# Scores spread one step earlier, and one addition in place of six for a head's sums, in the twelve-head layers of a graph and expert network

## The chip, the cores and the metric

The kernel runs on one core of one Trainium2 chip, as one program from the inputs in device memory to the output. The metric is the device time of one execution in microseconds. The median of three executions of the kernel before is 2973.8 us (2970.6 to 2978.53). One further execution was recorded by the profiler: it took 2971.53 us, and the span from its first to its last instruction is 2969.9 us.

## The reference

1250 nodes with 768 features and 20000 edges pass through three graph attention layers, a mixture of experts, two more graph attention layers and a second mixture of experts. The change touches the first two layers, which have twelve heads of width 64:

```python
def _gat_layer(x, W, attn_l, attn_r, bias, src, dst, num_heads, head_dim, use_elu):
    z = (x @ W).reshape(N, num_heads, head_dim)
    el = jnp.sum(z * attn_l, axis=-1)
    er = jnp.sum(z * attn_r, axis=-1)
    e = jax.nn.leaky_relu(el[src] + er[dst], NEG_SLOPE)
    m = jax.ops.segment_max(e, dst, num_segments=N)
    ex = jnp.exp(e - m[dst])
    denom = jax.ops.segment_sum(ex, dst, num_segments=N)
    alpha = ex / denom[dst]
    msg = alpha[:, :, None] * z[src]
    out = jax.ops.segment_sum(msg, dst, num_segments=N)
    out = out + z
    out = out + bias.reshape(1, num_heads, head_dim)
    if use_elu:
        out = jax.nn.elu(out)
    return out.reshape(N, num_heads * head_dim)
x = _gat_layer(node_features, W0, al0, ar0, b0, src, dst, 12, 64, True)
x = _gat_layer(x, W1, al1, ar1, b1, src, dst, 12, 64, True)
x = _gat_layer(x, W2, al2, ar2, b2, src, dst, 1, 768, False)
```

## The kernel before, in words

The edges are turned once into a dense table of counts (`edge_counts`, target columns by source tiles) and a table that is very negative where there is no edge (`no_edge_bias`, called MB). After that a layer is dense work. The 1250 nodes are ten tiles of 125 rows (T = 10, HT = 5, P = 125). In the code `L.batched` means a layer of twelve heads (`layers[0]` and `layers[1]`, called the first and the second layer below). Every engine has its own program; the order inside an engine is the written one, and engines meet at counting semaphores only.

**Projection of a layer.** For each tile t the engines do this in a ring. VectorE prepares the input (`prep(t)`: L1909, L1911, an exponential of ScalarE at L1520, L1913 in the second layer). TensorE transposes it (L1095), ScalarE copies the transpose, TensorE multiplies by the weights (`project(t)`, L1106, two column halves of six products; each fp32 product stands as two instructions in the trace), ScalarE copies both halves into z (`keep`, L1549), and VectorE forms the two scores per head (`score(t)`: two rounds of a product at L1945 and a sum at L1949, into `elr`). In the first layer this ring runs together with the building of the edge table.

**Between projection and heads (the handover).** The score of each source node has to stand on every partition as a row. TensorE makes such a row by a product with the identity: `spread_el` (L1178) for head 0, in three groups (tiles 0 to 3, 4 to 7, 8 and 9), from which VectorE takes the row maxima of head 0 in ten tiles per group (`max_part(g, tiles)`, L2009). `spread_scores` (L1221) does it for the target scores of head 0 and the source scores of head 1, ten tiles each. ScalarE copies those rows out (`copy_scores`, L1602 and L1603). Then TensorE transposes all scores (L1244), ScalarE copies them (L1611) and a DMA on SP's queue stores them (L678), from where later heads load their rows. TensorE opens four banks (`open_blocks`, L1311) once the rows are copied (`row1_sb`) and VectorE has the maxima of head 0 (`r_first`, set by L2076). With the banks open, ScalarE starts the blocks of head 0 (L1663).

**Heads.** A head is twenty blocks of 125 by 625 (half by source tile). Per block ScalarE does a relu (L1663), TensorE adds a row (L1327 in the first half of head 0, otherwise L1329), ScalarE takes the exponential (L1671, into one of four buffers), VectorE multiplies by the counts (`weights`, L2138), and TensorE sums over sources (L1341). VectorE also forms the row maxima for later heads (`max_tile`, L2038, 125 by 1250, ten per head). When a half of a head is summed, ScalarE copies the sums (L1681), TensorE turns them back (L1350), and VectorE finishes the half in three steps at fixed blocks (`finish_step`): the divisor (L2153), its reciprocal (L2158), and step 2. For the first half step 2 is one product from PSUM into a buffer (L2162). For the second half it is an addition of that buffer to z (L2165) and five fused products and additions of 64 columns from PSUM (L2168). The second half of head h is finished at blocks 7, 8 and 9 of head h + 1.

## Time and profile before

| | |
|---|---|
| median of three executions | 2973.8 us (2970.6 to 2978.53) |
| the profiled execution, and its span | 2971.53 us, 2969.9 us |
| PE (matmul) busy | 2693.4 us, 91% |
| DVE (VectorE) busy | 1778.6 us, 60% |
| ACT (ScalarE) busy | 1144.1 us, 39% |
| heads of the first and second layer | about 269 to 664 us, and 781 to 1172 us of the span |

The busy shares are means over stages that have different limits. The page also has a chain that ended last, followed back from the end; its longest entries are L1294 and L1106 of PE. In the stages that the change touches, the limits are better read from the busy time of each engine in a stretch and from the instructions in order of time.

A row in order of time reads: start in us, length in us, engine, line, operation, what it writes and reads with shape, count, and in brackets how long the engine stood idle before it and who ended that. TensorE's granted clock is a share of 2.4 GHz; 0.50 is the 1.2 GHz level.

### The profile page before, as it was taken

How to read it: one execution, taken by the hardware profiler on the slowest of the kernel's cores; microseconds unless marked ns; L12 is line 12 of the kernel's file. 1: busy time of each engine (PE TensorE's matmuls, PEld its weight loads, DVE VectorE, ACT ScalarE, POOL GpSimd, SP SyncE). 2: the span in 40 equal slices, each digit the busy share in tenths (PEclk: the TensorE clock that was granted, in tenths of full speed). 3: DMA queues.
4: the chain of work that ended last, by engine and by line, in shares of the span. 5: the costliest groups of instructions: out<-in, count | busy, mean ns of one | idle time of the engine just before them, and what ended most of it. 6: DMA issues, size and time to landing. Idle time of an engine off the chain costs nothing.

```text
span 2969.9 us, 38289 instructions
## 1 busy us (share of the span) xinstructions
PE 2693.4 (91%) x11765; PEld 1760.3 (59%) x11766; DVE 1778.6 (60%) x3595; ACT 1144.1 (39%) x1921; POOL 233.0 (8%) x316
## 2 busy tenths in 40 slices
PE   6998999999899998989689699789999899996996
PEld 4666555545555554656567344578887555565775
DVE  7887999966899996574411344686542334733111
ACT  1213999982499997220134111121111221201111
POOL 0000100100000100000011200000000000001332
PEclk9998999999999999999799899899999999997998
DMA  3000110010010101001355411112313110125655
GB/s 102 21 16 20 37 50 35 35 57 0 20 52 35 42 35 48 0 29 64 127 205 195 142 65 56 63 55 88 104 35 134 42 41 14 45 93 163 162 122 141
DMA packets 74212, 207.29 MB, mean 70 GB/s; under 512 B 11302, under 2 KB 24048, under 8 KB 71588
## 3 DMA queue, kind: packets, MB, share of 16 engines
q1 hardware_dynamic: 51189, 137.22, 12.8%
q0 software_dynamic: 15200, 49.29, 6.5%
q10 hardware_dynamic: 7700, 19.20, 1.8%
q8 instruction: 70, 1.15, 0.2%
q14 instruction: 53, 0.43, 0.0%
HBM read 153.93 MB, written 54.49 MB: 70 GB/s over the span
## 4 chain that ended last, share of the span: by engine, by line
PE 42%; DMA 6%; DVE 5%; issue 2%; ACT 1%; POOL 0%; ACTq 0%; SPq 0%; DVEq 0%; POOLq 0%
PE psum L1294 17%; PE psum L1106 11%; PE psum L1459 4%; PE psum L1468 4%; PE psum L1261 2%; DVE arena L1935 1%; DMA xn_rows<-arena 1%; DMA arena<-xn_rows,arena 1%; DVE arena L2125 1%; PE psum L1428 1%; PE psum L1394 1%; DMA arena<-y_rows,arena 1%; DMA arena<-raw 1%; PE psum L1095 0%; DMA arena<-in_L_w 0%
## 5 line engine op out<-in xcount | busy, mean ns | idle before, releaser
L1106 PE MATMUL psum<-arena 128*125 128x384 f32 (+1 forms) x1776 | 640.0, 518 | 4.4 <-ACT arena L1549 4.3
L1341 PE MATMUL psum<-arena 125*65 125x313 f32 (+1 forms) x1920 | 549.0, 426 | 1.6 <-DVE arena L2138 1.0
L1294 PE MATMUL psum<-arena 125*125 125x256 f32 (+3 forms) x2040 | 510.7, 411 | 4.8 <-DVE arena L2196 4.2
L1106 PEld LDWEIGHTS psum<-arena 128*125 128x125 f32 x1776 | 330.8, 189 | 282.6 <-issue 112.3
L1294 PEld LDWEIGHTS psum<-arena 125*125 125x125 f32 x2040 | 381.7, 188 | 123.7 <-DVE arena L2196 4.5
L2138 DVE SCALAR_TENSOR_TENSOR arena<-arena,edge_counts 125x625 f32<-125x625 f32 x480 | 378.9, 814 | 46.0 <-ACT arena L1671 46.0
L1341 PEld LDWEIGHTS psum<-arena 125*65 125x65 f32 x1920 | 260.5, 137 | 194.7 <-DVE arena L2138 10.2
L1671 ACT ACTIVATE arena<-psum,el 125x625 f32<-125x625 f32 x480 | 354.0, 780 | 52.9 <-PE psum L1327 19.9
L2038 DVE CUSTOM_DVE_ANT_0 arena<-arena,no_edge_bias 125x1250 bf16<-125x1250 f32 x250 | 365.1, 1460 | 12.8 <-ACT arena L1603 5.8
L1663 ACT ACTIVATE psum<-arena,el 125x625 f32<-125x625 f32 x480 | 357.2, 783 | 1.1 <-PE psum L1311 1.1
L1329 PE MATMUL psum<-row_parts,row_ones 128*125 128x313 bf16 (+1 forms) x920 | 211.0, 312 | 22.5 <-ACT psum L1663 8.9
L1935 DVE CUSTOM_DVE_ANT_0 arena<-arena 125x512 bf16<-125x512 f32 (+1 forms) x120 | 93.8, 782 | 192.7 <-ACT arena L1549 179.1
L1650 ACT ACTIVATE arena<-arena,el 125x625 f32<-125x625 f32 x120 | 97.5, 817 | 278.5 <-DVE arena L2125 278.4
L1459 PE MATMUL psum<-arena 128*128 128x128 f32 x1416 | 178.1, 287 | 13.8 <-issue 12.7
L1459 PEld LDWEIGHTS psum<-arena 128*128 128x128 f32 x1416 | 174.9, 202 | 23.2 <-issue 14.6
L1549 ACT ACTIVATE arena<-psum 125x384 f32 (+3 forms) x120 | 62.4, 524 | 315.6 <-PE psum L1106 311.6
L1329 PEld LDWEIGHTS psum<-row_parts,row_ones 128*125 128x125 bf16 x920 | 99.0, 135 | 140.2 <-ACT psum L1663 119.2
L1468 PE MATMUL psum<-arena 128*128 128x384 f32 x472 | 165.5, 498 | 14.6 <-ACT arena L1771 13.2
L2487 DVE TENSOR_TENSOR arena<-psum,arena 128x384 f32<-128x384 f32 x48 | 24.5, 553 | 194.7 <-POOLq L612 111.5
L1468 PEld LDWEIGHTS psum<-arena 128*128 128x128 f32 x472 | 87.2, 193 | 74.5 <-issue 25.3
L2180 DVE TENSOR_SCALAR small<-psum 125x1 f32<-125x1 f32 x60 | 9.3, 156 | 203.0 <-PE psum L1294 183.7
L1520 ACT ACTIVATE arena<-arena 125x768 f32<-125x768 f32 (+1 forms) x30 | 36.0, 1198 | 233.1 <-DVE arena L1880 155.7
(259 smaller groups left out, 2619.6 us busy)
## 6 DMA issues: line engine op xcount, KB each, us to landing
arena<-el_rows SPq DMA_DIRECT2D x45, 610.4 KB
arena<-in_L_ffn_W SPq DMA_DIRECT2D x16, 1152.0 KB, 8.6
arena<-in_L_w SPq DMA_DIRECT2D x16, 768.0 KB, 6.5
raw<-arena POOLq DMA_DIRECT2D x38, 250.0 KB, 3.1
y_rows<-arena SPq DMA_DIRECT2D x23, 384.0 KB, 2.6
arena<-raw SPq DMA_DIRECT2D x8, 1000.0 KB
arena<-in_x SPq DMA_DIRECT2D x20, 375.0 KB
xn_rows<-arena ACTq DMA_DIRECT2D x20, 375.0 KB
```

The lines of the kernel that those rows point to most:

```text
L1106: ins = e.matmul(bank[0:P, 0:w], L.xt[u][:, k, :], L.w_sb[:, k, at:at + w], start=(k == 0), stop=(k == L.KT - 1))
L1294: ins = e.matmul(banks[2 + 2 * (j % 2) + c][0:P, 0:w], Ph[half][:, s, d * P:(d + 1) * P], (L.zh[u] if L.spill else L.z)[:, s, at:at + w], ...
L1329: ins = e.matmul(o[:, at:to], row_ones[:, :], row_parts[u][:, half * HALF + at:half * HALF + to], start=False, stop=True, skip_group_check ...
L1341: ins = e.matmul(o, L.z[:, s, h, :], Ph[half][:, s, at:to], start=(s == 0), stop=(s == T - 1))
L1459: ins = e.matmul(banks[6][:, ci * ST:(ci + 1) * ST], M.w1s[u][:, k, ci * 128:(ci + 1) * 128], M.xgt[:, k, :], start=(k == 0), stop=(k == C ...
L1468: ins = e.matmul(banks[2 + c][:, 0:C // 2], M.ht[:, ci, :], M.w2s[u][:, ci, c * (C // 2):(c + 1) * (C // 2)], start=(ci == 0), stop=(ci == ...
L1650: e.activation(L.e[j % 2], L.m[j % 2], ACT.Exp, bias=L.el2[:, s, bass.ds(h, 1)]).then_inc(L.e_ready, 1)
L1663: e.activation(block_exponents(j), L.erb[u][:, half * HALF:(half + 1) * HALF], ACT.Relu, bias=L.el8[:, s, bass.ds(h, 1)], scale=1.0 - SLOP ...
L1671: e.activation(L.ex[j % 4], block_exponents(j), ACT.Exp, bias=L.el2[:, s, bass.ds(h, 1)]).then_inc(L.e_ready, 1)
L1935: ins = e.tensor_tensor_reduce(L.sjunk[:, 0:L.D], zt, L.al_b[r][:, h, :], 1.0, 0.0, ALU.mult, ALU.add, L.elr[:, t, r * L.H + h:r * L.H + h ...
L2038: st.add(e.tensor_tensor_reduce(L.junk, L.elb[u], MB[:, t, :], 1.0, -3.0e38, ALU.add, ALU.max, mx[:, t:t + 1]))
L2138: e.scalar_tensor_tensor(out=Ph[half][:, s, :], in0=L.ex[j % 4], scalar=2.0, in1=counts, op0=ALU.min, op1=ALU.mult).then_inc(L.p_ready, 1)
```

## The change

Four things are changed, in the twelve-head layers alone.

1. `spread_scores` now stands directly behind the last `project`, and waits only for the scores of nine tiles. It spreads both rows for tiles 0 to 7 (16 products). The group of tiles 8 and 9 of `spread_el` follows, and then the new `spread_last_scores` with tiles 8 and 9 of both rows (4 products). ScalarE copies four wide pieces after the first part and two narrow ones after the second. The buffer `prod` of the scores moves to another place, since the copied rows now land where it was while it is in use.
2. In the second layer VectorE takes nine of the ten tiles of `max_part(0)` in three portions ahead of `score(5)`, `score(6)` and `score(7)`, where it took all ten behind `score(7)`. For this TensorE's first group of `spread_el` stands ahead of the transposes for tile 6, not tile 7's projection, and the last four rounds of VectorE's loop are written out.
3. The finish of a head has a step 3. Step 2 of either half is one product from PSUM into its half of `scaled_sums`, and step 3 adds both halves to z by one addition of ten pieces of 64. Step 3 stands at block 10 of the next head.
4. Behind the last head step 3 follows step 2 directly.

```diff
@@ TensorE
-                spread_el(range(8, T))
+                spread_el(range(8, T))
+                spread_last_scores()
...
+            def spread_scores():
+
+                e.wait_ge(L.z_ready, L.since["z_ready"] + RING + NC * T)
+                e.wait_ge(L.scored, L.since["scored"] + 2 + T - 1)
+                for t in range(8):
+                    spread(1, t, banks[t // 4], t % 4 * P)
+                for t in range(8):
+                    ins = spread(L.H, t, banks[2 + t // 4], t % 4 * P)
+                ins.then_inc(L.r_spread, 1)
+
+            def spread_last_scores():
+
+                for n, column in enumerate((1, L.H)):
+                    for t in (8, 9):
+                        ins = spread(column, t, banks[4], (2 * n + t - 8) * P)
+                ins.then_inc(L.r_spread, 1)
+                e.wait_ge(L.row1_sb, L.since["row1_sb"] + 1)
@@ ScalarE
-                copy_scores(0, L.erb[0], banks[2:4])
-                copy_scores(1, L.elb[1], banks[0:2])
+                rows = L.elb[1], L.erb[0]
+                e.wait_ge(L.r_spread, L.since["r_spread"] + 1)
+                for n, o in enumerate(rows):
+                    for g in range(2):
+                        ins = e.activation(o[:, 4 * g * P:4 * (g + 1) * P], banks[2 * n + g][0:P, 0:4 * P], ACT.Copy)
+                ins.then_inc(L.row1_sb, 1)
+                e.wait_ge(L.r_spread, L.since["r_spread"] + 2)
+                for n, o in enumerate(rows):
+                    ins = e.activation(o[:, 8 * P:N], banks[4][0:P, 2 * n * P:2 * (n + 1) * P], ACT.Copy)
+                ins.then_inc(L.row1_sb, 1)
@@ VectorE
+        FIRST_PART = {5: range(0, 3), 6: range(3, 6), 7: range(6, 9), T - 2: range(9, T)}
...
+                for t in range(4, T - 2):
+                    prep(t + 2, t % 2, t // 2 + 1)
+                    if t > 4:
+                        max_part(0, FIRST_PART[t])
+                    score(t, t % 2)
...
-            max_part(0, range(T))
+            max_part(0, FIRST_PART[T - 2] if L is layers[1] else range(T))
             score(T - 2, 0)
             max_part(1, range(T))
             score(T - 1, 1)
@@ VectorE, finish_step
-                o = L.og[0][:, 0:HT * 64].rearrange("p (t f) -> p t f", t=HT)
-                if half == 0:
-                    e.tensor_tensor(o, sums[:, :, 0:64], rd.rearrange("p (t o) -> p t o", o=1).to_broadcast([P, HT, 64]),
-                                    ALU.mult).then_inc(L.out_done, 1)
+                if step == 2:
+                    e.tensor_tensor(L.scaled_sums[:, half * HT:(half + 1) * HT, :], sums[:, :, 0:64],
+                                    rd.rearrange("p (t o) -> p t o", o=1).to_broadcast([P, HT, 64]), ALU.mult).then_inc(L.out_done, 1)
                     return
-                st.add(e.tensor_tensor(L.z[:, 0:HT, h, 0:64], o, L.z[:, 0:HT, h, 0:64], ALU.add))
-                for d in range(HT):
-                    zh = L.z[:, half * HT + d, h, 0:64]
-                    ins = e.scalar_tensor_tensor(out=zh, in0=sums[:, d, 0:64], scalar=rd[:, d:d + 1], in1=zh, op0=ALU.mult, op1=ALU.add)
-                ins.then_inc(L.out_done, 1)
+                e.wait_ge(L.out_done, L.since["out_done"] + 2 + 2 * h + 2)
+                zh = L.z[:, :, h, 0:64]
+                st.add(e.tensor_tensor(zh, L.scaled_sums, zh, ALU.add))
...
-                    if not first and 0 <= j - FINISH_AT_BLOCK < 3:
+                    if not first and 0 <= j - FINISH_AT_BLOCK < 4:
                         finish_step(h - 1, 1, j - FINISH_AT_BLOCK)
```

TensorE around the end of the second layer's projection, before. L1106 is `project`, L1178 `spread_el`, L1221 `spread_scores`, L1244 the transposes of the scores.

```order
L1178 MATMUL psum<-ident,elr 125x125 x4
L1095 MATMUL psum<-ident,arena 128x125 x6
L1106 MATMUL psum<-arena 125x384 x12
L1095 MATMUL psum<-ident,arena 128x125 x6
L1106 MATMUL psum<-arena 125x384 x12
L1178 MATMUL psum<-ident,elr 125x125 x4
L1106 MATMUL psum<-arena 125x384 x12
L1178 MATMUL psum<-ident,elr 125x125 x2
L1221 MATMUL psum<-ident,elr 125x125 x20
L1244 MATMUL psum<-ident,elr 24x125 x10
```

The same place now. L1109 is `project`, L1205 `spread_el`, L1180 the products of `spread_scores` and `spread_last_scores`, L1259 the transposes.

```order
L1098 MATMUL psum<-ident,arena 128x125 x6
L1109 MATMUL psum<-arena 125x384 x12
L1205 MATMUL psum<-ident,elr 125x125 x4
L1109 MATMUL psum<-arena 125x384 x12
L1180 MATMUL psum<-ident,elr 125x125 x16
L1205 MATMUL psum<-ident,elr 125x125 x2
L1180 MATMUL psum<-ident,elr 125x125 x4
L1259 MATMUL psum<-ident,elr 24x125 x10
```

Sixteen of the twenty products have moved ahead of the last group of `spread_el`, which waits for the last score. The number of products is the same.

VectorE in the second layer, from the preparation of tile 8 to the score of tile 6, before: L1909 to L1913 are `prep`, L1945 and L1949 `score`. These rows lie in a loop, so registers are set between them.

```order
L1909 TENSOR_TENSOR arena<-arena 125x768
L76 REGISTER_ALU
L1911 TENSOR_SCALAR arena<-arena 125x768
L1913 SCALAR_TENSOR_TENSOR arena<-arena 125x768
L1928 ISA
L1945 ISA
L1945 TENSOR_TENSOR arena<-arena 125x768
```

The same place now: L1929 to L1933 are `prep`, L2013 is `max_part`, L1965 the product of `score`.

```order
L1929 TENSOR_TENSOR arena<-arena 125x768
L1931 TENSOR_SCALAR arena<-arena 125x768
L1933 SCALAR_TENSOR_TENSOR arena<-arena 125x768
L2013 ISA arena,small<-psum,no_edge_bias 125x500
L2013 ISA small 125x1
L2013 ISA arena,small<-psum,no_edge_bias 125x500
L2013 ISA small 125x1
L2013 ISA arena,small<-psum,no_edge_bias 125x500
L2013 ISA small 125x1
L1965 TENSOR_TENSOR arena<-arena 125x768
```

Three maxima now stand between the preparation and the score, and nothing is set in between.

VectorE at the finish of head 0, in head 1 of the first layer, at blocks 9 and 10, before. L2158 is the reciprocal of step 1, L2138 `weights`, L2165 and L2168 step 2, L2038 `max_tile`.

```order
L2158 RECIPROCAL small<-small 125x5
L2050 SCALAR_TENSOR_TENSOR small<-small 125x10
L2138 SCALAR_TENSOR_TENSOR arena<-arena,edge_counts 125x625
L2165 TENSOR_TENSOR arena<-arena 125x5x64
L2168 SCALAR_TENSOR_TENSOR arena<-psum,small,arena 125x64 x5
L2038 ISA arena,small<-arena,no_edge_bias 125x1250
L2038 ISA small 125x1
L2138 SCALAR_TENSOR_TENSOR arena<-arena,edge_counts 125x625 x2
```

The same place now: L2183 is the reciprocal, L2163 `weights`, L2186 step 2, L2191 step 3, L2063 `max_tile`.

```order
L2183 RECIPROCAL small<-small 125x5
L2075 SCALAR_TENSOR_TENSOR small<-small 125x10
L2163 SCALAR_TENSOR_TENSOR arena<-arena,edge_counts 125x625
L2186 TENSOR_TENSOR arena<-psum,small 125x320
L2063 ISA arena,small<-arena,no_edge_bias 125x1250
L2063 ISA small 125x1
L2163 SCALAR_TENSOR_TENSOR arena<-arena,edge_counts 125x625
L2191 TENSOR_TENSOR arena<-arena 125x10x64
L2163 SCALAR_TENSOR_TENSOR arena<-arena,edge_counts 125x625
```

Six operations at block 9 have become one, and one wider operation stands behind the maximum and the weights of block 10.

## Rows read from the trace of the kernel before

**Rows 1.** Busy time by engine while maxima run, first layer; then clock and DMA share.

```profile
347.12:630.00 282.88, 272.44 (x1181) 148.36 (x1180) 275.08 (x479) 268.29 (x406) 31.05 (x36) 1.00 0.09 36
```

**Rows 2.** Groups by line, eight heads of the first layer: busy, mean | idle before.

```profile
L2138 DVE SCALAR_TENSOR_TENSOR arena<-arena,edge_counts 125x625 f32<-125x625 f32 x160 | 126.7, 816 | 0.0
...
L1671 ACT ACTIVATE arena<-psum,el 125x625 f32<-125x625 f32 x161 | 118.9, 780 | 13.6 <-DVE arena L2138 7.0 <-PE psum L1329 3.6
```

**Rows 3.** VectorE in order of time: finishes in the first and second layer.

```profile
627.08 0.48 DVE L2162 TENSOR_TENSOR arena<-psum,small 125x320 f32<-125x320 f32 x1
...
657.30 0.49 DVE L2162 TENSOR_TENSOR arena<-psum,small 125x320 f32<-125x320 f32 x1
...
902.05 0.48 DVE L2165 TENSOR_TENSOR arena<-arena 125x320 f32 x1
...
933.63 0.48 DVE L2165 TENSOR_TENSOR arena<-arena 125x320 f32 x1
...
934.03 1.04 DVE L2168 SCALAR_TENSOR_TENSOR arena<-psum,small,arena 125x64 f32 x5
...
934.99 1.45 DVE L2038 CUSTOM_DVE_ANT_0 arena<-arena,no_edge_bias 125x1250 bf16<-125x1250 f32 x1
```

**Rows 4.** All engines in order of time: handover of the first layer.

```profile
252.85 0.49 ACT L1549 ACTIVATE arena<-psum 125x384 f32<-125x384 f32 x1 [3.38 <-PE psum L1106]
...
259.31 0.78 PE L1178 MATMUL psum<-ident,elr 125*125 125x125 f32 x2 [6.34 <-DVE elr L1949]
...
259.88 6.24 PE L1221 MATMUL psum<-ident,elr 125*125 125x125 f32 x40
...
263.93 0.17 DVE L2076 TENSOR_TENSOR small<-small 125x10 f32<-125x10 f32 x1
...
264.41 1.07 ACT L1602 ACTIVATE arena<-psum 125x500 f32<-125x500 f32 x2 [11.07 <-PE psum L1221]
...
268.21 1.03 PE L1311 MATMUL psum<-row_ones 128*125 128x512 bf16 x4
...
269.33 1.49 ACT L1663 ACTIVATE psum<-arena,el 125x625 f32<-125x625 f32 x2 [0.55 <-PE psum L1311]
```

**Rows 5.** VectorE groups by line, tiles 5 to 7 of the second layer.

```profile
L1945 DVE TENSOR_TENSOR arena<-arena 125x768 f32<-125x768 f32 x8 | 7.7, 958 | 3.5 <-ACT arena L1549 3.4
```

**Rows 6.** All engines in order of time: handover of the second layer.

```profile
750.21 0.68 DVE L2009 CUSTOM_DVE_ANT_0 arena<-psum,no_edge_bias 125x500 bf16<-125x500 f32 x1 [0.34 <-DVE elr L1949]
...
750.82 0.67 DVE L2009 CUSTOM_DVE_ANT_0 arena<-psum,no_edge_bias 125x500 bf16<-125x500 f32 x1
...
753.98 7.91 PE L1106 MATMUL psum<-arena 128*125 128x384 f32 x24
...
756.39 0.96 DVE L1945 TENSOR_TENSOR arena<-arena 125x768 f32<-125x768 f32 x1
...
761.98 0.49 ACT L1549 ACTIVATE arena<-psum 125x384 f32<-125x384 f32 x1 [3.38 <-PE psum L1106]
...
770.65 0.78 PE L1178 MATMUL psum<-ident,elr 125*125 125x125 f32 x2 [8.54 <-DVE elr L1949]
...
771.22 6.55 PE L1221 MATMUL psum<-ident,elr 125*125 125x125 f32 x40
...
775.26 0.17 DVE L2076 TENSOR_TENSOR small<-small 125x10 f32<-125x10 f32 x1
...
780.98 1.49 ACT L1663 ACTIVATE psum<-arena,el 125x625 f32<-125x625 f32 x2 [0.55 <-PE psum L1311]
```

**Rows 7.** Clock of TensorE in two stretches: third column from the right.

```profile
256.00:260.00 4.00, 0.69 (x3) 0.69 (x4) 3.64 (x7) 0.00 (x0) 0.00 (x0) 0.57 0.00 0
...
270.00:274.00 4.00, 3.74 (x20) 3.77 (x20) 0.00 (x0) 1.79 (x4) 1.38 (x4) 0.57 0.22 71
```

**Rows 8.** TensorE's first block rows in head 0, first and second layer.

```profile
270.26 4.49 PE L1327 MATMUL psum<-ident,small 125*125 125x125 f32 x24 [0.91 <-ACT psum L1663]
...
781.91 2.85 PE L1327 MATMUL psum<-ident,small 125*125 125x125 f32 x24 [0.91 <-ACT psum L1663]
```

More of the change, by code:

```diff
@@ L1203, in gat_tensor @@
             else:
-                with e.Fori(1 if L.late else 0, HT - 2) as i:
+                with e.Fori(1 if L.late else 0, HT - 3 if L.batched else HT - 2) as i:
                     for u in range(2):
                         both(2 * i + u, u, False)
+                if L.batched:
+                    both(4, 0, False)
+                    spread_el(range(0, 4))
+                    both(5, 1, False)
                 both(T - 4, 0, False)
-                spread_el(range(0, 4))
+                if not L.batched:
+                    spread_el(range(0, 4))
                 both(T - 3, 1, False)
@@ L2010, in max_part @@
                                                   ALU.add, ALU.max, part[g][:, t:t + 1]))
+            if not L.late and L is not layers[0]:
+                prep(0, 0, 0)
+                prep(1, 1, 0)
+            if L is layers[0]:
+                prepare_with_graph()
+            elif L.batched:
+                with e.Fori(0, HT - 3) as i:
+                    st.enter(i, 6 + (8 if L.prep == "ln" else 2))
+                    for u in range(2):
+                        prep(2 * i + 2 + u, u, i + 1)
+                        score(2 * i + u, u)
+                    st.leave(HT - 3)
+                for t in range(4, T - 2):
[3 more added lines that the diff above has]
+                    score(t, t % 2)
+            else:
+                for t in range(T - 2):
+                    prep(t + 2, t % 2, t // 2 + 1)
+                    score(t, t % 2)
             if not L.batched and L.inner is not None:
                 e.memset(L.z_ones, 1.0).then_inc(L.ones, 1)
-            max_part(0, range(T))
+            max_part(0, FIRST_PART[T - 2] if L is layers[1] else range(T))
             score(T - 2, 0)
```

57 lines of the change are left out of this document (15 added, 42 removed).

## The prediction

> **What bounds the kernel now.** I read the table of busy time first and set it aside: 91% for PE and 60% for DVE are means over stages with other limits. The change touches the heads of two layers and the handover before them, so I read those stretches alone.
>
> Busy time by stretch comes first. Over 283 us of heads in the first layer VectorE is busy 275.1 us, ScalarE 268.3 us and TensorE 272.4 us [rows 1]. All three look full, so the question is which one the others wait for. The groups by line answer it: over eight heads VectorE's weights (L2138) stood idle 0.0 us before 160 instructions, while ScalarE's exponentials (L1671) waited 13.6 us, 7.0 of it for VectorE [rows 2]. VectorE sets the pace while row maxima run beside the blocks. From one L2165 to that of the next head is 933.63 - 902.05 = 31.58 us [rows 3]. The last head of a layer, which forms no maxima, shows where the others would stop it: 657.30 - 627.08 = 30.22 us [rows 3]. So VectorE may become faster by up to 1.36 us a head before another engine is the bound.
>
> Then the instructions in order of time through the two handovers. In the first layer z is complete at 252.85 + 0.49 = 253.34, but TensorE stands idle 6.34 us until VectorE has the last score at 259.31 [rows 4]. Only then do 40 instructions of L1221 spread the rows (6.24 us), ScalarE waits 11.07 us for them, copies, and the banks open at 268.21. VectorE had head 0's maxima (L2076) at 263.93 + 0.17 = 264.10. The chain that ends last is therefore score, spread, copy, open; ScalarE's first relu of head 0 starts at 269.33, 1.12 us behind the start of the opening [rows 4]. The second layer has the same chain: idle 8.54 us until 770.65, spread 6.55 us, L2076 finished at 775.43, relu at 780.98 [rows 6].
>
> **Spreading earlier, first layer.** The 16 products of the first part are 32 of the 40 instructions, so 6.24 x 32/40 = 5.0 us [rows 4]. They can start at 253.4, behind z and the ninth score, and end at 258.4, before the last score at 259.31, so they delay nothing. ScalarE's four wide copies cost 1.07/2 = 0.535 us each, 2.1 us, and end near 260.6. Tiles 8 and 9 of head 0 then take about 0.6 us, the last four products 8/40 x 6.24 = 1.25 us, to about 261.2. Two narrow copies are at most 0.54 each, to 262.3. Transposes and their first copy are two to three steps of that size, so all of this is ready near 263.3. What is late next is VectorE: it is not moved in this layer, so its maxima stay at 264.10. Banks open there, and the relu follows at 264.10 + 0.05 + 1.12 = 265.3 in place of 269.33: **4.1 us**. Behind the moved products in TensorE's queue stands only the last group of `spread_el`; it would be late if the spreads took over 5.9 us. If the cover is gone, each us that the copies need past 263.3 takes from the gain only after 0.8 us. The DMA of the scores on SP's queue moves with this chain, and is needed a head later.
>
> **Second layer: nine maxima moved into the projection.** A maximum steps by 750.82 - 750.21 = 0.61 us [rows 6]; a portion of three costs 1.8 us. They are put where VectorE waits for z. Over tiles 4 to 7 that wait was 3.4 us for the four scores together, 0.85 us each [rows 5]. The written-out rounds drop the register work of a loop; the 0.34 us that VectorE stood idle at the loop's end before L2009 is the nearest row [rows 6]. So a portion overruns by about 1.8 - 0.85 - 0.34 = 0.6 us, 1.8 us for three. TensorE needs each prepared tile only when a 7.91 us projection is done [rows 6], and this takes most of the overrun; I take 0.6 us of lateness for the last projection, from one portion. Bounds: 0 and 1.8 us.
>
> Now VectorE meets score 8 with one maximum instead of ten ahead. Before, score 8 began at 756.39, though its z was copied about when the last projection began, at 753.98. With the lateness it begins at 754.6, 1.8 us sooner. From there to the last score is one unbroken run of 770.65 - 756.39 = 14.26 us [rows 6], so the last score is ready at 768.9, and the maxima at 775.43 - 1.8 = 773.6. The spreads start at 763.1, take 6.55 x 32/40 = 5.2 us, to 768.3, again just before the last score; the copies and the last products end near 771.6, transposes about 1 us later. VectorE is again what is late last: relu at 773.6 + 1.17 = 774.8 instead of 780.98, **6.2 us**. If the portions do not fit at all and the last score stays at 770.65, it is 775.43 + 1.17 = 776.6, 4.4 us. If they fit fully it is 6.8 us.
>
> **Finishing a head.** Before, step 2 of the second half held VectorE from 933.63 to 934.99, 1.36 us [rows 3]. Now it is one product from PSUM; L2162 shows the same length as the 320 column addition, 0.48 us, and that addition let the next start after 934.03 - 933.63 = 0.40 us. The new addition has 640 columns. No row shows one. 320 columns last 0.48 us [rows 3] and 768 last 0.96 [rows 6], 1.07 ns a column, so 640 last 0.82 us, and with the same overlap of 0.08 us hold the engine 0.74. Together 1.14, a gain of 0.22 us a head. Without any overlap they hold it 0.48 + 0.82 = 1.30, a gain of 0.06; at 1.07 ns a column with no fixed part the addition is 0.68, a gain of 0.28. I take 0.22, as both kinds of row are near. The Trainium skill, "VectorE: DVE Perf Modes", section "The TRN2 errata", has (N + 151)/0.96 ns for an fp32 tensor_tensor; it would make the 640 columns 0.82 us, as an estimate, and by it the sum is the same.
>
> The gain counts in heads 1 to 9 of both layers, where VectorE sets the pace: 18 x 0.22 = **4.0 us** (1.1 to 5.0). In heads 10 and 11 fewer or no maxima run, and VectorE has time anyway. Behind the last head the steps are in a row: 0.48 + 0.82 against 0.40 + 1.04, which I cost at nothing. Step 3 adds a wait on VectorE's own product of a block earlier; queued behind it are the weights of block 11, for which TensorE and ScalarE wait, but the product is over by then. PSUM is given back to TensorE sooner, which nothing waits for.
>
> **Sum.** 4.1 + 6.2 + 4.0 = 14.3 us. From the profiled 2971.53 that gives 2957.2; the median of the runs is 2.3 us above it, and medians are what is compared, so 2973.8 - 14.3 = **2959.5 us**.
>
> **The clock.** After the idle stretch TensorE's granted clock is 0.57 of full in 256 to 260, and it is 0.57 again in 270 to 274 [rows 7]: mixtures of the 1.2 and the 2.4 GHz level. The first rows of head 0 took 4.49 us for two blocks in the first layer and 2.85 us in the second [rows 8], 1.64 us apart, and five such pairs make the half head. The idle stretch shrinks to fractions of a us ahead of the spreads. If the clock then stays at 2.4 GHz, the first layer gains some three pairs, 3 x 1.64 = 4.9 us, less what VectorE's maxima hide, about 4. If the low stretch merely falls elsewhere, the second layer may lose as much. I take nothing. The Trainium skill, "TensorE: Matmul & The Clock Gate", section "Part 1: The HAM clock gate", says that the low clock is the default and activity releases it. The trace agrees on the fall after the idle stretch. By that rule the first of these two cases is the one to expect, and the sum would be about 4 us larger.
>
> **Rivals.**
> - *The clock stays up* in the first half of head 0: 14.3 + 4 = 18.3, 2955.5 us. For it: rows 7 and 8. Against it: the second layer had the longer idle stretch and the faster first rows.
> - *Step 3 gives nothing in the heads*: it stands behind a maximum (1.45 us) and the weights of block 10, and holds back block 11 just there. 10.3 us are left, 2963.5 us. Against it: four buffers lie between ScalarE and VectorE, and block 9 is lighter by 1 us.
> - *The portions overrun*: 4.4 in the second layer, and a low clock costs 2 in its head 0: 4.1 + 2.4 + 4.0 = 10.5, 2963.3 us.
> - *Slower*: the same burst at block 10 stalls ScalarE, and ScalarE cannot make it good, since its own floor of 30.2 is near 31.6. The burst is 1.45 + 0.8 + 0.74 = 3.0 us without a result for two blocks. It decides from 10.3/20 = 0.5 us a head on; at 1.2 us a head for 20 heads it costs 24, less 10.3: 13.7 slower, 2987.5 us.
> - *It does nothing at the handover*, because the copies or transposes end later than the maxima by the whole gain: 4.0 us, 2969.8. Against it: ScalarE's 11.07 us of waiting is what the copies can move into.
>
> **How the numbers follow.** Forecast 0.48, clock up 0.15, nothing in the heads 0.12, portions overrun 0.12, slower 0.04, nothing at the handover 0.04; 0.05 is for shifts in later stages of either sign. A change of under 0.3% (8.9 us) is about what these runs cannot tell from none. Faster by more than that: the first two nearly whole and most of the next two, 0.83. Same: 0.13. Slower: 0.04. The low end takes the clock case and the upper ends of the terms: 6.8 + 5.0 + 4.1 + 4 = 20, and 2.5 us for the scatter of the runs: 2951. The high end takes the low ends, 4.1 + 4.4 + 1.1 = 9.6, and 3 us of scatter: 2967.5.
>
> **What would show it.** TensorE's new spreads should begin within 0.3 us of the last copy of z in both layers. The first relu should come about 1.2 us behind the head's first maxima, near 265.3 and 774.8 less the 4 us gained before. The distance of two finishes should fall from 31.58 to about 31.36, with VectorE's wait before the weights still near 0. The 640 column addition should last 0.82 us. If relu follows ScalarE's copies instead, the order of what is late is wrong; if the distance stays at 31.5, VectorE was not the bound, or the step stands badly.

## The result, and where the time went

| | before | changed |
|---|---|---|
| median of six executions each | 2973.89 us (2970.6 to 2979.25) | 2959.32 us (2955.99 to 2966.27) |
| profiled execution, span | 2971.53, 2969.9 us | 2955.99, 2954.3 us |
| DVE busy | 1778.6 us | 1778.5 us |

The ratio is 0.9953, with a 95% interval of 0.9941 to 0.9964: 10.7 to 17.5 us faster, 14.6 by the medians. The forecast was 14.3 us. The sum came out, but not by its terms. To see this I took marks from each trace, and all distances run from the start of one to the start of the next: the last copy of z, the first relu of head 0, the product of step 2 for the first half of head 0, of head 10 and of head 11, and then the next layer's last copy of z. The rows below add up to 15.6 us, what the span fell by. The stretches left out, from the start to the first layer's z, from head 10 to head 11, and behind the second layer's head 11, changed by at most 0.12 us each.

| stretch (us) | before | changed | gain | forecast |
|---|---|---|---|---|
| last z to first relu, first layer | 16.48 | 12.26 | 4.2 | 4.1 |
| relu to first half of head 0 | 45.66 | 42.72 | 2.9 | 0 (clock) |
| head 0 to head 10 | 312.09 | 312.05 | 0.0 | 2.0 |
| head 11 to last z of the second layer | 104.68 | 104.80 | -0.1 | -0.6 |
| last z to first relu, second layer | 19.00 | 11.97 | 7.0 | 6.8 |
| relu to first half of head 0 | 42.02 | 40.35 | 1.7 | 0 (clock) |
| head 0 to head 10 | 311.98 | 312.07 | -0.1 | 2.0 |

So the handovers gave 11 us, the new finish gave nothing between head 0 and head 10, and 4.6 us lie in the first halves of head 0, where the forecast had seen TensorE's clock as a risk. The experiments below show that these 4.6 us come and go without the change.

The line of busy time of the changed kernel's page is nearly that of before:

```profile
PE 2676.6 (91%) x11765; PEld 1746.2 (59%) x11766; DVE 1778.5 (60%) x3499; ACT 1143.4 (39%) x1921; POOL 238.5 (8%) x316
```

DVE is the number to see: its busy time fell by 0.1 us, where the finish alone should have taken off about 4.

Handover of the first layer, changed kernel, all engines in order of time (start, length, engine, line, what; in brackets the idle time ahead):

```profile
252.97 0.49 ACT L1564 ACTIVATE arena<-psum 125x384 f32<-125x384 f32 x1 [3.38 <-PE psum L1109]
...
253.51 3.75 PE L1180 MATMUL psum<-ident,elr 125*125 125x125 f32 x32 [0.64 <-ACT arena L1564]
...
259.43 0.48 PE L1205 MATMUL psum<-ident,elr 125*125 125x125 f32 x2 [1.95 <-DVE elr L1969]
...
263.78 0.17 DVE L2101 TENSOR_TENSOR small<-small 125x10 f32<-125x10 f32 x1
...
264.09 1.05 PE L1326 MATMUL psum<-row_ones 128*125 128x512 bf16 x4 [0.74 <-DVE small L2101]
...
265.23 1.49 ACT L1683 ACTIVATE psum<-arena,el 125x625 f32<-125x625 f32 x2 [1.44 <-PE psum L1326]
```

The 32 spread instructions start 0.05 us behind the copy of z and last 3.75 us, not 5.0: in [rows 4] they ran after the idle stretch, partly at the low clock. They then wait for the last score, as before, but only two plus eight instructions are left behind it. The opening of the banks waited for VectorE's L2101, which sets the relu to 265.23; the forecast had 265.3.

The same in the second layer, to be held against [rows 6]:

```profile
746.92 0.96 DVE L1965 TENSOR_TENSOR arena<-arena 125x768 f32<-125x768 f32 x1 [2.59 <-ACT arena L1564]
747.01 7.91 PE L1109 MATMUL psum<-arena 128*125 128x384 f32 x24
...
755.56 3.75 PE L1180 MATMUL psum<-ident,elr 125*125 125x125 f32 x32 [0.64 <-ACT arena L1564]
...
761.18 0.48 PE L1205 MATMUL psum<-ident,elr 125*125 125x125 f32 x2 [1.65 <-DVE elr L1969]
...
765.52 0.17 DVE L2101 TENSOR_TENSOR small<-small 125x10 f32<-125x10 f32 x1
...
765.84 1.05 PE L1326 MATMUL psum<-row_ones 128*125 128x512 bf16 x4 [1.74 <-DVE small L2101]
...
766.98 1.49 ACT L1683 ACTIVATE psum<-arena,el 125x625 f32<-125x625 f32 x2 [2.47 <-PE psum L1326]
```

Score 8 now starts 0.09 us ahead of the last projection, where it stood 756.39 - 753.98 = 2.41 us behind it [rows 6], and VectorE even waited 2.59 us for its z: the portions fit. From there to the relu it is VectorE's chain again. z itself came only 0.12 us later, where 0.6 was set down for the portions; over all profiles this stretch takes 104.3 to 105.7 us, so 0.12 can't be told from nothing.

The heads are where the forecast missed. VectorE and GpSimd at the finish of a head in the second layer, changed kernel:

```profile
949.24 0.49 DVE L2186 TENSOR_TENSOR arena<-psum,small 125x320 f32<-125x320 f32 x1
...
949.64 1.45 DVE L2063 CUSTOM_DVE_ANT_0 arena<-arena,no_edge_bias 125x1250 bf16<-125x1250 f32 x1
...
949.82 1.42 POOL L882 CAST arena<-arena 10x125 bf16<-10x125 f32 x1 [27.55 <-ACT arena L1659]
...
951.01 0.88 DVE L2163 SCALAR_TENSOR_TENSOR arena<-arena,edge_counts 125x625 f32<-125x625 f32 x1
951.31 0.87 POOL L884 TENSOR_TENSOR arena<-arena 10x125 f32<-10x125 f32 x1
...
951.82 1.04 DVE L2191 TENSOR_TENSOR arena<-arena 125x640 f32 x1
...
952.24 0.76 POOL L886 CAST arena<-arena 10x125 bf16<-10x125 f32 x1
...
952.79 0.88 DVE L2163 SCALAR_TENSOR_TENSOR arena<-arena,edge_counts 125x625 f32<-125x625 f32 x1
...
953.09 0.85 POOL L888 TENSOR_TENSOR arena<-arena 10x125 bf16<-10x125 f32 x1
953.59 1.66 DVE L2063 CUSTOM_DVE_ANT_0 arena<-arena,no_edge_bias 125x1250 bf16<-125x1250 f32 x1
...
955.18 1.52 DVE L2163 SCALAR_TENSOR_TENSOR arena<-arena,edge_counts 125x625 f32<-125x625 f32 x2
```

And what stands in the kernel before around the last three [rows 3]:

```profile
934.21 0.28 POOL L879 CAST arena<-arena 10x125 bf16<-10x125 f32 x1 [28.26 <-ACT arena L1639]
934.57 0.40 POOL L881 TENSOR_TENSOR arena<-arena 10x125 f32<-10x125 f32 x1
...
935.03 1.56 POOL L883 CAST arena<-arena 10x125 bf16<-10x125 f32 x1
...
936.37 1.81 DVE L2138 SCALAR_TENSOR_TENSOR arena<-arena,edge_counts 125x625 f32<-125x625 f32 x2
...
938.10 1.45 DVE L2038 CUSTOM_DVE_ANT_0 arena<-arena,no_edge_bias 125x1250 bf16<-125x1250 f32 x1
```

GpSimd splits each head's rows into parts by four small operations, which ScalarE's copy of the row releases. Before, the first two ran while VectorE did its five products from PSUM, and took 0.28 and 0.40 us. Now VectorE does an operation with two operands in SBUF at that moment, and the rest of the burst meets more of them: the addition lasts 1.04 us, a maximum 1.66 for 1.45. From the start of step 2 to the same point (step 2, two maxima, two weights) it is 939.48 - 933.63 = 5.85 us before (939.48 is 1.38 behind the second maximum's start) and 955.18 - 949.24 = 5.94 now. Groups by line over ten heads of the first layer (busy, mean ns | idle before), changed kernel and then before:

```profile
L2063 DVE CUSTOM_DVE_ANT_0 arena<-arena,no_edge_bias 125x1250 bf16<-125x1250 f32 x94 | 138.5, 1473 | 1.3
...
L882 POOL CAST arena<-arena 10x125 bf16<-10x125 f32 x10 | 11.7, 1172 | 270.5 <-ACT arena L1659 270.5
...
L2191 DVE TENSOR_TENSOR arena<-arena 125x640 f32 x8 | 8.3, 1032 | 0.0
```

```profile
L2038 DVE CUSTOM_DVE_ANT_0 arena<-arena,no_edge_bias 125x1250 bf16<-125x1250 f32 x94 | 137.1, 1458 | 1.3
...
L879 POOL CAST arena<-arena 10x125 bf16<-10x125 f32 x10 | 2.9, 289 | 275.4 <-ACT arena L1639 275.4
```

That GpSimd is the cause was at this point a reading of the trace. It needed experiments.

### The profile page after: what moved, and what is told of

Read it like the earlier page. It is cut to its first block, busy times and chain, and to the rows that moved or that the text cites. A ratio compares the mean times of both kernels' runs of the same rounds, so it can differ in the third digit from the quotient of the medians.

```text
span 2954.3 us, 38105 instructions
## 1 busy us (share of the span) xinstructions
PE 2676.6 (91%) x11765; PEld 1746.2 (59%) x11766; DVE 1778.5 (60%) x3499; ACT 1143.4 (39%) x1921; POOL 238.5 (8%) x316
## 4 chain that ended last, share of the span: by engine, by line
PE 42%; DMA 6%; DVE 6%; issue 2%; ACT 1%; POOL 0%; ACTq 0%; DVEq 0%; SPq 0%; POOLq 0%
PE psum L1309 17%; PE psum L1109 11%; PE psum L1474 4%; PE psum L1483 4%; PE psum L1276 2%; DMA arena<-xn_rows,arena 2%; DVE arena L1955 1%; DMA xn_rows<-arena 1%; PE psum L1443 1%; DVE arena L2150 1%; PE psum L1409 1%; DMA arena<-raw 1%; DMA arena<-y_rows,arena 1%; PE psum L1098 1%; DMA out_x<-arena 0%
## 5 line engine op out<-in xcount | busy, mean ns | idle before, releaser
L1109 PE MATMUL psum<-arena 128*125 128x384 f32 (+1 forms) x1776 | 638.7, 517 | 4.8 <-ACT arena L1564 4.5
L1109 PEld LDWEIGHTS psum<-arena 128*125 128x125 f32 x1776 | 330.2, 189 | 282.2 <-issue 111.0
L2163 DVE SCALAR_TENSOR_TENSOR arena<-arena,edge_counts 125x625 f32<-125x625 f32 x480 | 379.6, 812 | 38.2 <-ACT arena L1691 38.2
L2063 DVE CUSTOM_DVE_ANT_0 arena<-arena,no_edge_bias 125x1250 bf16<-125x1250 f32 x250 | 368.1, 1472 | 8.1 <-DMA arena<-el_rows 4.8
L1474 PE MATMUL psum<-arena 128*128 128x128 f32 x1416 | 173.8, 283 | 13.3 <-issue 12.2
L1474 PEld LDWEIGHTS psum<-arena 128*128 128x128 f32 x1416 | 170.8, 198 | 22.8 <-issue 14.3
```

What stands on the lines that cost most here:

```text
L1109: ins = e.matmul(bank[0:P, 0:w], L.xt[u][:, k, :], L.w_sb[:, k, at:at + w], start=(k == 0), stop=(k == L.KT - 1))
L1474: ins = e.matmul(banks[6][:, ci * ST:(ci + 1) * ST], M.w1s[u][:, k, ci * 128:(ci + 1) * 128], M.xgt[:, k, :], start=(k == 0), stop=(k == C ...
L2063: st.add(e.tensor_tensor_reduce(L.junk, L.elb[u], MB[:, t, :], 1.0, -3.0e38, ALU.add, ALU.max, mx[:, t:t + 1]))
L2163: e.scalar_tensor_tensor(out=Ph[half][:, s, :], in0=L.ex[j % 4], scalar=2.0, in1=counts, op0=ALU.min, op1=ALU.mult).then_inc(L.p_ready, 1)
```

## The experiments

There are three sets (e1 to e4, e5 to e8, e9 to e11), each on one chip, and each is compared with runs of the kernel before on that chip. The label of a run stands in bold. Distances between marks are given as (first layer, second layer).

**e1_spread: the earlier spreading alone.** The changed kernel with the finish and the maxima as before.

```diff
 both(T - 1, 1, True)
+if L.batched:
+    spread_scores()
 spread_el(range(8, T))
+if L.batched:
+    spread_last_scores()
```

> The early spreading alone, in both layers; the order of the maxima and the finish of a head stay as before. If the handover and the clock carry the whole gain: the first layer gives 4.1 us up to the first relu of head 0 and some 3 us more in the first half of head 0, as in the changed kernel; the second layer gives only 775.43 + 1.17 - 780.98 = 4.4 us plus about 0.4 for the faster products, and about 1.7 us in head 0. Sum 13.5 us, some 2960. If the narrower finish carried part of the gain, this run must stay short of that by the 4 us of the finish: about 2964.

Measured 2966.73 us against 2974.02, ratio 0.9974 (0.9961 to 0.9986). Last z to relu (12.25, 14.74): gains of 4.2 and 4.3 us. The heads did not move (312.10, 311.94). The expected time was missed both ways, 2960 and 2964, since the first halves of head 0 took (48.41, 43.63): slower than before, with the same early spreading that stood ahead of (42.72, 40.35) in the changed kernel.

**e2_finish: the new finish alone.**

```diff
-if not first and 0 <= j - FINISH_AT_BLOCK < 3:
+if not first and 0 <= j - FINISH_AT_BLOCK < 4:
     finish_step(h - 1, 1, j - FINISH_AT_BLOCK)   # steps 2 and 3 as in the change
```

> The new finish of a head alone, on the kernel before. Theory one (VectorE saves 0.22 us a head on its own, but the wide addition of two operands in SBUF collides with GpSimd's four operations, which before ran beside the five products from PSUM): the distance of finishes over eight heads of the first layer stays at 253.0 us within 0.4, the time stays within 1 us of before. Rival (the finish helps, and something in the early spreading ate it in the changed kernel): eight heads take 251.3 us and the kernel is 4 us faster, 2970.

Measured 2971.68 us, ratio 0.9985 (0.9975 to 0.9996). Head 0 to head 10 is (312.09, 312.12), against (312.09, 311.98): the finish gives nothing in the heads. In its profile the first half of head 0 was fast (42.71, 40.35), although up to there the kernel does what before does in (45.66, 42.02). That was a second sign that the clock's part is not the change's. The time was expected within 1 us of before; the median is 2.3 us below it (2974.02), and the interval, 1.2 to 7.4 us, leaves out none. In the profile no stretch with a finish in it is shorter beyond the scatter of profiles, so where the timed executions gain this is not shown.

**e3_no_pool_old and e4_no_pool_new: without GpSimd's four operations**, for heads 2 to 11, in the kernel before and in the changed one. Only GpSimd's signals are left, so later heads work with rows that are not theirs.

```diff
 # part_rows, GpSimd
+if h >= 2:
+    e.sem_inc(row_step, 3)
+    e.sem_inc(L.parted, 1)
+    continue
```

> The kernel before, without GpSimd's four operations for heads 2 to 11 of both layers (the rows of earlier heads are stored again, so the row values are not those of the reference). Under theory one the old finish loses something too without cover: VectorE's operations beside GpSimd lengthen the eight heads by perhaps 0.5 us each; they come to about 249 us. Rival (ScalarE or TensorE sets the pace): 253.0 stays.

> The changed kernel, also without GpSimd's four operations for heads 2 to 11 of both layers. Under theory one the 640 column addition lasts 0.82 us in every head instead of 1.03, and eight heads take 8 x 0.22 = 1.8 us less than in the run without these operations and with the old finish. Rival (the finish gains nothing because ScalarE sets the pace): the two runs have the same distance.

Head 0 to head 10 is (308.79, 308.77) with the old finish and (306.70, 306.71) with the new one: 2.09 us, or 0.23 a head over nine heads. That is the forecast's 0.22. In both layers each of these nine distances is shorter by 0.22 to 0.24 us (mostly 31.06 for 31.29), and the one to head 10, where the forecast had no gain, is the same. GpSimd's operations cost the old finish 312.09 - 308.79 = 3.3 us, and the new one 312.05 - 306.70 = 5.35. The same place of the changed kernel without them (L2190 is step 2, L2195 the addition, L2167 the weights, L2067 the maximum):

```profile
949.54 0.48 DVE L2190 TENSOR_TENSOR arena<-psum,small 125x320 f32<-125x320 f32 x1
949.94 1.45 DVE L2067 CUSTOM_DVE_ANT_0 arena<-arena,no_edge_bias 125x1250 bf16<-125x1250 f32 x1
...
951.32 0.80 DVE L2167 SCALAR_TENSOR_TENSOR arena<-arena,edge_counts 125x625 f32<-125x625 f32 x1
952.03 0.82 DVE L2195 TENSOR_TENSOR arena<-arena 125x640 f32 x1
952.77 0.80 DVE L2167 SCALAR_TENSOR_TENSOR arena<-arena,edge_counts 125x625 f32<-125x625 f32 x1
953.49 1.45 DVE L2067 CUSTOM_DVE_ANT_0 arena<-arena,no_edge_bias 125x1250 bf16<-125x1250 f32 x1
...
954.87 1.52 DVE L2167 SCALAR_TENSOR_TENSOR arena<-arena,edge_counts 125x625 f32<-125x625 f32 x2
```

The addition lasts 0.82 us and holds VectorE for 952.77 - 952.03 = 0.74, both as forecast. The stretch from step 2 to the second pair of weights is 5.33 us, against 5.94 with GpSimd. So it is GpSimd's operations that take the gain of the finish.

**e5_old_finish: everything but the finish**, and **e6_after_again: the changed kernel unaltered**, on another chip.

```diff
-if not first and 0 <= j - FINISH_AT_BLOCK < 4:
+if not first and 0 <= j - FINISH_AT_BLOCK < 3:
     finish_step(h - 1, 1, j - FINISH_AT_BLOCK)   # step 2 as before, no step 3
```

> The changed kernel with the finish of a head as before, so with the early spreading and the portions of maxima alone. By the first runs the new finish moves the heads by nothing (312.05 against 312.09 us), so this one should be as fast as the changed kernel, within 1.5 us, at about 2960, with the second layer's first relu at the same distance of 12.0 us behind z. Rival: outside the profiler the finish does gain its 4 us, and this run is at 2963 to 2964.

> The changed kernel again, unaltered, for a second profile and for times on the same chip as the run with the old finish. If the 4.6 us gained in the first halves of head 0 (42.7 and 40.4 us from relu to finish, against 45.7 and 42.0) belong to the change, they come again within 0.3 us. If they are a matter of when TensorE's clock happens to fall, the two distances come out anywhere between 40.3 and 48.4 us, as over the four runs so far.

Before had 2971.08 us there. e5: 2963.4, ratio 0.9970 (0.9958 to 0.9982). e6: 2960.73, ratio 0.9967 (0.9955 to 0.9979), 10.4 us by the medians. Heads (312.09, 311.92) and (312.06, 312.02): again no difference. z to relu of the second layer is 12.07 us in e5, as expected. Its median is 2.7 us above that of e6, more than the 1.5 expected and inside the rival's 2963 to 2964. Its seven executions run from 2954.27 to 2966.46 and the two intervals overlap, so the runs can't tell e5 from e6. But they do not show either that the new finish is worth nothing outside the profiler: e2 and e5 both leave room for some 2 us. What did differ between two profiles of the very same kernel is the first half of head 0 in the first layer: 42.72 us in the first, 48.38 in e6. Stretches of the changed kernel's first profile, then of e6 (TensorE's granted clock is third from the right):

```profile
256.00:260.00 4.00, 2.05 (x19) 1.86 (x18) 3.76 (x7) 2.02 (x4) 0.00 (x0) 1.00 0.00 0
260.00:264.00 4.00, 3.35 (x18) 2.10 (x16) 3.83 (x23) 2.06 (x5) 0.00 (x0) 0.57 0.00 0
264.00:268.00 4.00, 3.00 (x22) 2.42 (x23) 2.14 (x6) 1.87 (x4) 0.88 (x3) 1.00 0.25 61
268.00:272.00 4.00, 1.73 (x17) 1.54 (x15) 2.08 (x2) 3.92 (x5) 0.49 (x2) 1.00 0.32 126
```

```profile
256.00:260.00 4.00, 2.05 (x19) 1.86 (x18) 3.86 (x6) 2.03 (x4) 0.00 (x0) 1.00 0.00 0
260.00:264.00 4.00, 2.44 (x20) 1.78 (x20) 3.79 (x24) 1.94 (x5) 0.00 (x0) 1.00 0.02 5
264.00:268.00 4.00, 2.58 (x12) 2.00 (x13) 2.49 (x8) 1.68 (x3) 0.52 (x2) 0.77 0.27 81
268.00:272.00 4.00, 3.95 (x19) 3.67 (x18) 0.35 (x1) 2.07 (x2) 0.85 (x3) 0.50 0.26 102
```

Up to 260 the two are alike, and TensorE did the same. Then both have a low stretch, but not at the same place. In the first it is 260 to 264 (0.57), behind the copies of z, where VectorE's maxima are what is waited for and cover it, and from 264 the clock is full again but for part of 276 to 284 (0.65, 0.92). In e6 it is full up to 264 and low from there to past 284 (0.77, four stretches at 0.50, 0.67), in the first blocks of head 0, where nothing covers it.

In the second layer e6 repeats the first profile: 40.35 us both times, at full clock. There the proof is another: e8 below has the same instructions as the changed kernel up to there and took 45.45 us, and e2, with the handover of before, took 40.35.

**e7_keep_busy: the kernel before with TensorE's idle stretch filled** by products whose result nothing uses.

```diff
 both(T - 1, 1, True)
+if L.batched:
+    keep_busy(34)   # 24 behind project(T - 1, 1) in the first layer
 spread_el(range(8, T))
```

> The kernel before, with discarded products that fill TensorE's idle stretch before the last score in both layers (24 and 34 products into two free banks, about 5.6 and 8.0 us at the 2.4 GHz level). If the idle stretch lowers the clock: the 40 instructions of the spreads take 4.7 us instead of 6.2 and 6.5, the relu comes 1.5 and 1.8 us sooner, and with a clock that stays up head 0's first half takes 42.7 and 40.4 us; 3.3 to 8 us in all, 2966 to 2970. If the clock does not depend on that stretch, nothing changes and it is within 1 us of before.

The first filling of the idle stretch, and its end:

```profile
252.60 5.40 PE L1120 MATMUL psum<-ident,elr 125*125 125x125 f32 x48
...
259.32 0.48 PE L1185 MATMUL psum<-ident,elr 125*125 125x125 f32 x2 [1.10 <-DVE elr L1958]
```

The 40 spread instructions behind it lasted 4.53 us, against 6.24 and 6.55, and z to relu fell by 2.0 and 2.3 us (14.52, 16.72). The granted clock is 1.00 from 256 to 264, where it was 0.57 before. So the low clock did cost about 2 us at each handover of the kernel before. But head 0 took (44.34, 44.42), not the 42.7 and 40.4 expected, and within what other runs show. Measured 2967.94 us against 2971.08, ratio 0.9994 (0.9984 to 1.0003): 3.1 us by the medians, but the interval holds none, so the clock alone is not shown to be worth anything in the time.

**e8_no_add: the addition cut to one element** for heads 1 to 10, all else as changed; nearly all of the addition is left out.

```diff
-st.add(e.tensor_tensor(zh, L.scaled_sums, zh, ALU.add))
+if h is None or (isinstance(h, int) and h in (0, L.H - 1)):
+    st.add(e.tensor_tensor(zh, L.scaled_sums, zh, ALU.add))
+else:
+    st.add(e.tensor_tensor(zh[:, 0:1, 0:1], L.scaled_sums[:, 0:1, 0:1], zh[:, 0:1, 0:1], ALU.add))
```

> The changed kernel, where the 640 column addition of the finish writes only one column for heads 1 to 10 (their sums are left out of z but for that column). If VectorE sets the pace in the heads, each head gets shorter by what the addition holds, 0.74 us and the 0.2 us of its collision with GpSimd: eight heads take 253.2 - 8 x 0.8 = 246.8 or less. If ScalarE or TensorE sets it, eight heads stay above 251.

The heads took (306.64, 306.62), 5.4 us less. All of it lies in the eight distances from head 1 to head 9, which fell from 31.65 to 30.97 us, 0.68 each. The addition had held VectorE 0.97 us, and the operation in its place holds it 0.30 (it lasts 0.37), so 0.67 was taken from VectorE and all of it arrives. VectorE still bounds the heads. Eight heads are 247.8 us, 1 us above the line drawn and far below the rival's 251.

This run also shows the clock inside the new handover. z to relu took (13.15, 12.85) here, 0.9 us longer in both layers than in the changed kernel, and the whole difference is TensorE opening the banks: its four products (L1326) lasted 1.94 us at a granted clock of 0.50, against 1.05 at 1.00. They stand on the chain that ends last. e11 shows the same in both layers and e9 in the first.

**e9_block_13: step 3 three blocks later.**

```diff
-if not first and 0 <= j - FINISH_AT_BLOCK < 4:
+if not first and 0 <= j - FINISH_AT_BLOCK < 3:
     finish_step(h - 1, 1, j - FINISH_AT_BLOCK)
+if not first and j == 13:
+    finish_step(h - 1, 1, 3)
```

> The changed kernel with step 3 (the 640 column addition) at block 13 instead of 10, when GpSimd's four operations are over. The addition should last 0.82 us again instead of 1.03. Theory one (what counts is that GpSimd's operations no longer run beside reads of PSUM, wherever the addition stands): they now collide with the maxima and weights of blocks 10 to 12 instead, and from head 0's to head 10's finish it stays at 312.0 us within 0.5. Rival (it is the place of the addition that costs): 0.21 us a head come back, 310.1 us, in both layers, 3.8 us together.

Both theories missed. The heads grew to (314.09, 314.10), 2.0 us each. The time is 2971.15 us against 2973.26 for the kernel before, ratio 0.9994 (0.9984 to 1.0003), which can't be told from none; the unaltered changed kernel was not timed in this set. VectorE and GpSimd behind a finish of e9:

```profile
959.31 1.83 DVE L2163 SCALAR_TENSOR_TENSOR arena<-arena,edge_counts 125x625 f32<-125x625 f32 x2
...
961.07 1.54 DVE L2063 CUSTOM_DVE_ANT_0 arena<-arena,no_edge_bias 125x1250 bf16<-125x1250 f32 x1
961.37 1.50 POOL L888 TENSOR_TENSOR arena<-arena 10x125 bf16<-10x125 f32 x1
...
962.54 1.72 DVE L2163 SCALAR_TENSOR_TENSOR arena<-arena,edge_counts 125x625 f32<-125x625 f32 x2
...
964.18 0.81 DVE L2191 TENSOR_TENSOR arena<-arena 125x640 f32 x1
965.13 1.46 DVE L2063 CUSTOM_DVE_ANT_0 arena<-arena,no_edge_bias 125x1250 bf16<-125x1250 f32 x1
```

The addition is clear of GpSimd and lasts 0.81 us, yet holds VectorE 0.95. What stands in its old place is a maximum and weights, and they are slowed in its stead: two pairs of weights step 1.76 and 1.64 us, where the changed kernel has 0.81 + 0.80 and then 1.44. With a maximum of 1.47 for 1.59 the sum is 965.13 - 959.31 = 5.82, against 956.62 - 951.01 = 5.61 in the changed kernel, and 0.2 a head is what the heads grew by. Why the clear addition is followed by a gap of 0.14 us is open.

**e10_portions: the portions of maxima alone**, on the kernel before.

```diff
+FIRST_PART = {5: range(0, 3), 6: range(3, 6), 7: range(6, 9), T - 2: range(9, T)}
...
-            max_part(0, range(T))
+            max_part(0, FIRST_PART[T - 2] if L is layers[1] else range(T))
```

> The portions of maxima alone, second layer, on the kernel before: spreading and finish as before. The last score comes 1.8 us sooner by the forecast, and in the changed kernel the second layer's handover gained 2.8 us more than with the early spreading alone. So the relu should stand 19.0 - 2.6 = 16.4 us behind z here, the first layer's 16.5 to 17.5 stay, and the heads stay at 312.0. Rival (the portions only help where the spreading is early): 19.0 stays.

z to relu of the second layer: 16.13 us, 2.9 less than before. With the 4.3 of e1 that is 7.2, near the 7.0 of both together. The rival, that the portions help only with the early spreading, is out. The one timed run, 2975.03 us, says nothing: in its profile the first half of head 0 of the second layer took 47.70 us for 42.02.

**e11_pool_add: the addition moved to GpSimd**, in search of a faster version.

```diff
 # GpSimd, behind the rows of head h + 2
+e.tensor_tensor(zh, L.scaled_sums, zh, ALU.add).then_inc(L.added, 1)
```

> A version to beat both: the changed kernel, with the 640 column addition on GpSimd, which has time, instead of VectorE. VectorE waits for it only before it writes the next head's scaled sums, ten blocks later. Without that addition ten heads took 306.6 us instead of 312.05. GpSimd's addition shares VectorE's way to SBUF: by the four operations there now, which cost VectorE 5.35 us over ten heads for about 1.4 us of their own work a head, an addition of some 1.5 us costs about as much again, so 312 stays at worst and 308 at best for ten heads: between 0 and 8 us faster than the changed kernel, likeliest 3. Rival: GpSimd's addition is so slow (over 10 us) that VectorE waits for the buffer, and the heads get longer.

It is slower: 2981.28 us against 2973.26, ratio 1.0031 (1.0019 to 1.0043), heads (318.05, 318.03). Its groups over ten heads (L2176 is the weights, L882 the addition):

```profile
L2176 DVE SCALAR_TENSOR_TENSOR arena<-arena,edge_counts 125x625 f32<-125x625 f32 x200 | 172.4, 887 | 1.0 <-ACT arena L1703 1.0
...
L882 POOL TENSOR_TENSOR arena<-arena 125x640 f32<-125x640 f32 x10 | 14.5, 1446 | 0.0
```

The weights last 887 ns on average for 813: 20 x 0.074 = 1.5 us a head, more than the 0.97 that the addition had held VectorE. Of all versions that compute the whole, the changed kernel has the lowest medians; only e5 can't be told from it.

## Why the forecast was right in its sum and wrong in a step

**Bound of the heads: right.** VectorE is what the others wait for. Less work on it shortens the heads, by all that is taken away (e8), and they lengthen when its operations do (e11).

**Spreading earlier, first layer: right**, 4.1 us by the relu, 4.1 forecast, with VectorE's maxima late last as said. Two durations on the way were too long by the clock (3.75 us against 5.0), which the cover hid.

**Second layer: right in mechanism, 0.7 us too small.** The net gain is 7.03 - 0.12 = 6.9 us against 6.2. The lateness of z was 0.12 us, not 0.6, and the rest is the distance from z to the relu, 11.97 us for 12.2. The two parts are additive (e1, e10). Both handovers were costed without the clock, and the profile shows them at full clock where the banks are opened; at the low level 0.9 us less is left of each (e8).

**Finishing a head: wrong.** This is the step that failed: 4.0 us forecast, 0.0 measured. The prices were right one by one: the product, the 640 columns at 0.82 us, the 0.74 that they hold the engine. What the step left out is the second user of the same memory. It took its durations from rows where VectorE was alone, and did not ask what ran beside the five products from PSUM. Without GpSimd's operations the gain is 0.23 us a head. With them the old finish pays 31.57 - 31.29 = 0.28 us a head and the new one 31.65 - 31.06 = 0.59, and 0.31 more to pay for 0.23 saved is a loss of 0.08. That is so in most distances behind the first two. In the first two the old finish pays about as much as the new one (0.50 to 0.61 us), and there 0.15 to 0.24 of the gain stay. The first layer has one more such distance, the fifth, at 31.80 before. Together it is 0.0 over ten heads. The low bound of the term, 0.06 a head, was no bound, as it still took VectorE alone. The rival that "step 3 gives nothing in the heads" had the size right but another cause, the place at block 10; e9 shows that the place three blocks on is worse.

**The clock at nothing: right as an expectation, wrong for the profile.** The profile gained 4.6 us in the first halves of head 0. Over all profiles that stretch takes from 42.7 to 48.4 us in the first layer and from 40.4 to 47.7 in the second, and one kernel alone shows 42.72 and 48.38. The Trainium skill, "TensorE: Matmul & The Clock Gate", section "Part 1: The HAM clock gate", says of the start of a kernel that the number of products at the low clock varies from run to run of the same kernel. The traces agree, here in the middle of one: the two profiles have their low stretches at different places, 260 to 264 us and from 264 to past 284. The prediction read the same section as speaking for a gain at head 0 and gave that rival 0.15; by the runs it is not an effect of the change.

**The sum.** What the change itself does by the marks is 4.1 + 6.9 = 11.0 us. The measured 14.6 (10.7 to 17.5) on the first chip and 10.4 (6.2 to 13.4, from its interval of 0.9955 to 0.9979 and 2971.08) on the second both hold it. That the first lies on the forecast's 14.3 is partly luck: a lost term of 4.0 stands against clock and scatter of about the same size. What stays open is whether the new finish gains something in executions without the profiler; e2 and e5 against e6 would allow some 2 us, and no stretch of a profile shows it.

## What to carry to other kernels

Before replacing operations that read PSUM by ones with two operands in SBUF, look at GpSimd's rows beside them: a count of columns prices the new operation only while GpSimd is idle. The price is what GpSimd's operations cost with the new code less what they cost with the old, and it takes two runs without them to read it. Check a forecast by distances between marks in the trace, stretch by stretch, not by its sum; two missed terms can cancel. And profile one kernel twice before crediting a stretch that starts after an idle TensorE to the change.

## What the runs showed of the hardware

- GpSimd and VectorE slow each other, in both directions. A GpSimd cast of 10 by 125 takes 0.28 us beside VectorE's products from PSUM, and 1.42 us when it starts 0.18 us into a maximum with two SBUF operands that lasts 1.45. Beside GpSimd, VectorE's 640 column addition goes from 0.82 to 1.04 us, weights from 0.80 to 0.88, a maximum from 1.45 to 1.66. The Trainium skill, "SBUF — State Buffer", section "Who interferes with whom", says that a VectorE instruction with two SBUF inputs contends with a GpSimd instruction that reads SBUF, and that one with at most one SBUF input, outside the modes that use both ports, does not. The cast's two durations agree. The same section of the Trainium skill calls the shared pair of ports an exclusive lock, and says of those modes that the one that issues first has it for its whole instruction while the other is blocked. The cast fits that. The addition is lengthened by only 0.22 us while GpSimd's operations beside it last 0.87 and 0.76; these hold GpSimd's own waiting too (such operations take 0.28 and 0.40 us beside reads of PSUM), and no run here separates the two.
- The contention moves with the work: an addition taken out of GpSimd's way (e9) puts others into it, and 0.2 us a head are lost.
- The same 32 or 40 small fp32 instructions cost 3.75 us (32) and 4.53 us (40) when TensorE has just been busy, and 6.24 to 6.55 us (40) behind an idle stretch of 6.3 to 8.5 us, partly at the low clock. Four products of 512 columns take 1.05 us at a granted clock of 1.00 and 1.94 at 0.50.
- One program shows its low stretch at different places in two executions: mainly 260 to 264 us in one, from 264 to past 284 in the other. The first half of head 0 takes 42.72 us in the first and 48.38 in the second.
